# First stage by pairs of chunks: transposes of two chunks together, one exponential for four images, its scale and shift on VectorE

## The chip, the core and the metric

The kernel runs on one core of a Trainium2 chip. The time is the device time of one execution in microseconds, and comparisons are made between medians of several executions. Five engines work side by side and wait for each other by semaphores: TensorE (PE in the profile; its weight loads are PEld), VectorE (DVE), ScalarE (ACT), GpSimd (POOL) and SyncE (SP), which issues the DMAs.

## The reference

An image is 32x32 positions by 128 channels, and there are 32 images. The reference first adds a layer of the log of products of exponentials, with weights of their own for each position, and then an attention over the positions of each image:

```python
    B, V, H, CIN, S = (32, 32, 32, 128, 128)
    log_w = jax.nn.log_softmax(jnp.log(accumulators), axis=2)
    xs = jnp.transpose(x, (1, 2, 0, 3))
    x_max = jnp.max(xs, axis=-1, keepdims=True)
    w_max = jnp.max(log_w, axis=2, keepdims=True)
    prod = jnp.einsum('vhbk,vhks->vhbs', jnp.exp(xs - x_max), jnp.exp(log_w - w_max))
    out_scopes_first = jnp.log(prod) + x_max + w_max
    ...
    x = x + _L0_conv_ref(_gn(x), L0_conv_accumulators)
    x = x + _L1_conv_ref(_gn(x), L1_conv_global_feat, L1_conv_pos, ...)
```

`_gn` is a group norm: for each image and group of four channels it takes off the mean and divides by the deviation. The accumulators are 1024 matrices of 128x128, one for each position: 64 MB, which have to be read once. The second layer (attention over 1024 positions for each of the 32 images) is not touched by the change.

## The kernel before

X holds all images in SBUF, channels on the partitions, as [128, 32 images, 1024 positions]. The group norm is kept as a scale RS and a shift NB for each channel and image, so that the exponential of the normed input is `exp(RS * x + NB)`.

The first stage goes through 64 chunks (NCH) of 16 positions (CP). For each chunk SP loads the weights of its 16 positions (1 MB) into one of four slots of Wt (WS = 4); the load of chunk c waits until the products of chunk c-4 are done (L298). Eight chunks (GCH) make a group of 128 positions, for which ET holds the exponentials of all 32 images; ET has two halves, one read by the products of this group and one filled for the next.

What one chunk needs, engine by engine:

- **PE** runs `sums(c)` (4 matmuls with ones, L1174, which sum the weights over the channels), `transposes(c-2)` (4 transposes of 128x128, L1195) and `products(c)` (16 matmuls, L1184). In the profile each such matmul shows twice. `sums` and `products` use a quarter of the array's columns each, four side by side ("128*32"); transposes use the whole array ("128*128").
- **ACT** runs `exps` (L492): four exponentials of 128x128, one for each of four images of the next group, whose instruction applies RS and NB; and `logs(c)` (L500), one logarithm of products and sums together into LL. LL has two buffers, so that `logs(c)` waits for the transposes of chunk c-2.
- **POOL** runs `difference(c)` (L408): log of the products less log of the sums, 128x512, both operands in SBUF.
- **DVE** runs `add_logs(c)` (L850), which adds the transposed result from PSUM into X, and, once a quarter of the positions is complete (from chunk 16 on), two pieces of the statistics for the next group norm (`piece`, L751).

Every engine works through its own instructions in the order of the program; a wait at the head holds up all that is behind it. The sums and products of chunk c write PSUM buffer c % 2, so `sums(c)` waits for `logs(c-2)`. What follows the first stage (the second group norm from L867 on, spilling images, then attention) starts when the last chunk is added.

Of the kernel before, what the change touches and what calls it, by code (L numbers as in the profile page):

```python
# [9 lines left out]
ALU = mybir.AluOpType  # L10
ACT = mybir.ActivationFunctionType
# [3 lines left out]
B = 32  # L15
# [14 lines left out]
NCH = NPOS // CP  # L30
GP = 128
GCH = GP // CP
NGR = NPOS // GP
WS = 4
LOADS = 16
# [2 lines left out]
NS = 12  # L38
# [26 lines left out]
def build(nc, x, acc, adj_w, aff_w, aff_b, ln_g, ln_b, out, norm_rows, factor_rows):  # L65
    ctx = ExitStack()
    with ctx:
        def sem(name):
            return ctx.enter_context(nc.semaphore(name))

        def sb(name, shape, dt=F32, c=ctx):
            return c.enter_context(nc.sbuf_tensor(name, shape, dt))

        X = sb("X", [P, B, NPOS])
# [10 lines left out]
        RS = sb("RS", [P, B])  # L85
        NB = sb("NB", [P, B])
# [23 lines left out]
        ET = sb("ET", [P, 2, B, GP], c=l0)  # L110
# [58 lines left out]
        stat_steps = sem("stat_steps")  # L169
        stat_sums = sem("stat_sums")  # L170
        stat_roots = sem("stat_roots")
        exps_ready = sem("exps_ready")
        products_ready = sem("products_ready")
        logs_ready = sem("logs_ready")
# [303 lines left out]
        def _(act):  # L478
# [4 lines left out]
            def roots(i):  # L483
                _, lo, hi = BATCHES[i]
                act.wait_ge(stat_steps, NS * i + 8)
                act.activation(yr[:, lo:hi], vv[:, lo:hi], ACT.Ln).then_inc(stat_roots, 1)
                act.wait_ge(stat_roots, 2 * i + 1)
                act.activation(yr[:, lo:hi], yr[:, lo:hi], ACT.Exp, scale=-0.5).then_inc(stat_roots, 1)

            def exps(g, images):  # L490
                for b in images:
                    act.activation(ET[:, g % 2, b, :], X[:, b, g * GP:(g + 1) * GP], ACT.Exp,  # L492
                                   bias=NB[:, b:b + 1], scale=RS[:, b:b + 1]).then_inc(exps_ready, 1)

            def logs(c):
                act.wait_ge(products_ready, c + 1)
                if c >= 2:
                    act.wait_ge(transposed, c - 1)
                u = c % 2
                act.activation(LL[:, u, :, :], PS[:, 2 * u:2 * u + 2, :], ACT.Ln).then_inc(logs_ready, 1)  # L500
# [26 lines left out]
            for i in range(3):  # L527
# [6 lines left out]
                    statistics(1)  # L534
                act.wait_ge(stat_steps, NS * (i + 1))
                exps(0, range(*BATCHES[i][1:]))
            per = B // GCH
            for c in range(NCH):
                g, i = divmod(c, GCH)
                if g + 1 < NGR:  # L540
                    if i == 0 and g:
                        act.wait_ge(products_ready, GCH * g)
                    exps(g + 1, range(i * per, (i + 1) * per))
                logs(c)

            def token_squares(b):
                if b == 0:
                    act.wait_ge(stat_steps, 4 * NS)
                elif b == 1:
                    act.wait_ge(spilled[0], 16)  # L550
                    act.wait_ge(away_read, 1)
                else:
                    if b == BATCHES[3][2]:
                        act.wait_ge(stat_steps, 5 * NS)
                    act.wait_ge(nT_ready, b - 1)
                    act.wait_ge(values_made, 2 * (b - 1))
                if b == B - AWAY:
                    act.wait_ge(returned, 16 * AWAY)
                act.activation(ZT[b % 2], X[:, place(b), :], ACT.Square, bias=NB[:, b:b + 1], scale=RS[:, b:b + 1])\
                    .then_inc(sq_ready, 1)  # L560
# [174 lines left out]
        def _(dve):  # L735
# [13 lines left out]
            def piece(turn, m, b):  # L749
                w = NPOS // PIECES[turn]  # L750
                return dve.bn_stats(st[:, b, m, :], X[:, b, m * w:(m + 1) * w])  # L751
# [16 lines left out]
            def batch_sums(i):  # L768
                _, lo, hi = BATCHES[i]
                dve.wait_ge(stat_pieces, i + 1)  # L770
                if i in (1, 2):

                    dve.wait_ge(act_steps, 5 * ACT_UPTO[i])
                if i:
                    dve.wait_ge(stat_sums, 2 * i)
                dve.tensor_reduce(gsum[:, lo:hi], parts(i)[:, :, :, :, 1], AX.XY, ALU.add).then_inc(stat_steps, 1)
# [23 lines left out]
            def batch_variances(i):  # L800
                _, lo, hi = BATCHES[i]
                dve.wait_ge(stat_sums, 2 * i + 2)
                dve.tensor_scalar(vv[:, lo:hi], sums_of(i)[:, B + lo:B + hi], 1.0 / (NPOS * GC), GN_EPS, ALU.mult, ALU.add)\
                    .then_inc(stat_steps, 1)

            def batch_scales(i):
                _, lo, hi = BATCHES[i]
                at = NS * i
                v, y, a = vv[:, lo:hi], yr[:, lo:hi], gvar[:, lo:hi]
                dve.wait_ge(stat_roots, 2 * i + 2)  # L810

                dve.scalar_tensor_tensor(out=a, in0=v, scalar=-0.5, in1=y, op0=ALU.mult, op1=ALU.mult)\
                    .then_inc(stat_steps, 1)
                dve.wait_ge(stat_steps, at + 9)
                dve.tensor_tensor(a, a, y, ALU.mult).then_inc(stat_steps, 1)
                dve.wait_ge(stat_steps, at + 10)
                dve.scalar_tensor_tensor(out=RS[:, lo:hi], in0=a, scalar=1.5, in1=y, op0=ALU.add, op1=ALU.mult)\
                    .then_inc(stat_steps, 1)
                dve.wait_ge(stat_steps, at + 11)
                dve.scalar_tensor_tensor(out=NB[:, lo:hi], in0=mean[:, lo:hi], scalar=-1.0, in1=RS[:, lo:hi],  # L820
                                         op0=ALU.mult, op1=ALU.mult).then_inc(stat_steps, 1)
# [23 lines left out]
            per = NCH // PIECES[1]  # L845
            ipc = B // per
            def add_logs(c):
                dve.wait_ge(transposed, c + 1)
                xc = X[:, :, c * CP:(c + 1) * CP].rearrange("p b (q j) -> p b q j", j=CJ)
                dve.tensor_tensor(xc, TR[c % 2].rearrange("p (j q b) -> p b q j", j=CJ, q=Q), xc, ALU.add)\  # L850
                    .then_inc(x_added, 1)
                m, i = divmod(c, per)
                if m:
                    if i == 0:
                        dve.wait_ge(x_added, per * m)
                    for b in range(i * ipc, (i + 1) * ipc):
                        piece(1, m - 1, b)

            for c in range(NCH - 1):
                add_logs(c)  # L860

            def last_pieces(lo, hi):
                for b in range(lo, hi):
# [282 lines left out]
        def _(pe):  # L1146
# [21 lines left out]
            def sums(c):  # L1168
                u, slot = c % 2, c % WS
                pe.wait_ge(weights_loaded[slot], 16 * (c // WS + 1))  # L1170
                if c >= 2:
                    pe.wait_ge(logs_ready, c - 1)
                for q in range(Q):
                    pe.matmul(PS[32 * q:32 * q + 32, 2 * u + 1, :], ones[:, :],  # L1174
                              Wt[:, slot, q * CJ:(q + 1) * CJ, :].rearrange("k i s -> k (i s)"), start=True, stop=True)

            def products(c):
                u, slot = c % 2, c % WS
                g, i = divmod(c, GCH)
                if i == 0:  # L1180
                    pe.wait_ge(exps_ready, B * (g + 1))
                for j in range(CJ):
                    for q in range(Q):
                        last = pe.matmul(PS[32 * q:32 * q + 32, 2 * u, j * C:(j + 1) * C],  # L1184
                                         ET[:, g % 2, :, i * CP + q * CJ + j], Wt[:, slot, q * CJ + j, :],
                                         start=True, stop=True)
                last.then_inc(products_ready, 1)

            def transposes(c):
                u = c % 2  # L1190
                pe.wait_ge(diff_ready, c + 1)
                if c >= 2:
                    pe.wait_ge(x_added, c - 1)
                for j in range(CJ):
                    last = pe.transpose(TR[u][:, j * C:(j + 1) * C], LL[:, u, 0, j * C:(j + 1) * C], ident[:, :])  # L1195
                last.then_inc(transposed, 1)

            for c in range(NCH + 2):
                if c < NCH:
                    sums(c)  # L1200
                if c >= 2:
                    transposes(c - 2)
                if c < NCH:
                    products(c)

            def three(out_, lh, ll, rh, rl, start=True, stop=True):
                pe.matmul(out_, lh, rh, start=start, stop=False)  # L1207
# [243 lines left out]
```

## Time and profile before

| | us |
|---|---|
| median of 3 runs | 1120.37 |
| lowest and highest run | 1118.96, 1120.86 |
| span of the profiled execution, first to last instruction | 1118.2 |
| first weights' sums to the last add of the first stage | 52.15 to 224.70 |

The profiled execution is known by its span alone; a run's time has some 2 us around such a span (1120.37 less 1118.2 is 2.2). The views below give starts and durations in us from the span's start; an instruction's duration is longer than the distance to the next one where the engine overlaps them. "DMA share" is the mean busy share of the 16 DMA engines.

### The profile page before, as it was taken

The numbers are of one execution on the slowest core, as the hardware profiler recorded it, in microseconds if no ns is written. First come the engines' busy times: TensorE is split into PE (matmuls) and PEld (weight loads), VectorE is DVE, ScalarE is ACT, GpSimd is POOL, SyncE is SP. The second block draws the span as 40 slices with busy tenths as digits, with TensorE's granted clock in tenths as the row PEclk, the third lists the DMA queues.
The fourth block names the chain that finished last, engine by engine and source line by source line (L and its number), as shares of the span: only waits on it lengthen the run. The fifth ranks groups of instructions, "written<-read, shape, count | busy, mean of one in ns | idle before, by whom it ended". The sixth has DMA issues, their size and how long they took to land.

```text
span 1118.2 us, 19802 instructions
## 1 busy us (share of the span) xinstructions
PE 1034.9 (93%) x7144; PEld 784.9 (70%) x7144; DVE 804.3 (72%) x1385; ACT 911.4 (82%) x1703; POOL 536.2 (48%) x267
## 2 busy tenths in 40 slices
PE   1199999968999999999999999999999999999994
PEld 0055555546887877777777777777777788777772
DVE  7723555578777777777777777777777777777776
ACT  1699999538888888888888888888888888888784
POOL 0044455503355555555555555555555555555543
PEclk9999999969999999999999999999999999999998
DMA  8989999730122222222322222223222222222213
GB/s 358 397 330 403 411 404 406 312 151 19 57 77 77 77 76 77 76 76 76 105 104 96 101 107 96 95 80 100 86 77 77 76 76 76 77 77 77 76 57 115
DMA packets 33421, 159.13 MB, mean 142 GB/s; under 512 B 4268, under 2 KB 4904, under 8 KB 23080
## 3 DMA queue, kind: packets, MB, share of 16 engines
q1 hardware_dynamic: 33320, 157.82, 37.1%
q8 instruction: 59, 0.97, 0.4%
q14 instruction: 42, 0.34, 0.1%
HBM read 136.97 MB, written 20.83 MB: 141 GB/s over the span
## 4 chain that ended last, share of the span: by engine, by line
PE 84%; DMA 7%; DVE 4%; ACT 1%; issue 1%; POOL 1%; SPq 1%; POOLq 0%; ACTq 0%; DVEq 0%
PE PS L1207 22%; PE PS L1208 21%; PE PS L1209 21%; PE PS L1225 5%; DMA Wt<-acc 4%; PE PS L1184 4%; PE PS L1174 4%; PE PS L1219 2%; PE PS L1195 2%; DMA X<-x 2%; DVE st L751 2%; PE PS L1213 2%; DMA NU<-factor_rows 0%; SPq L294 0%; PE PS L1240 0%
## 5 line engine op out<-in xcount | busy, mean ns | idle before, releaser
L928 DVE TENSOR_TENSOR Pl<-PS,Ph 128x512 fp32r<-128x512 f32 x512 | 348.1, 690 | 183.6 <-ACT PS L603 178.7
L602 ACT ACTIVATE Ph<-PS 128x512 fp32r<-128x512 f32 x384 | 235.0, 612 | 94.8 <-PE PS L1209 92.1
L603 ACT ACTIVATE PS<-PS 128x512 f32<-128x512 f32 x512 | 305.7, 611 | 7.9 <-PE PS L1209 7.9
L1207 PE MATMUL PS<-Ph,hh 128*128 128x512 f32 x512 | 206.4, 403 | 0.3 <-DVE Pl L928 0.3
L1208 PE MATMUL PS<-Pl,hh 128*128 128x512 f32 x512 | 200.0, 391 | 0.0
L1207 PE MATMUL PS<-uTh,nTh 128*128 128x512 f32 x512 | 199.9, 390 | 0.0
L1209 PE MATMUL PS<-uTh,nTl 128*128 128x512 f32 x512 | 199.6, 390 | 0.0
L1208 PE MATMUL PS<-uTl,nTh 128*128 128x512 f32 x512 | 199.6, 390 | 0.0
L1209 PE MATMUL PS<-Ph,hl 128*128 128x512 f32 x512 | 199.5, 390 | 0.0
L425 POOL TENSOR_TENSOR hl<-X,hh 128x1024 fp32r<-128x1024 f32 (+1 forms) x33 | 77.2, 2339 | 195.4 <-ACT hh L587 169.1
L408 POOL TENSOR_TENSOR LL<-LL 128x512 f32<-128x512 f32 x64 | 82.6, 1290 | 137.5 <-ACT LL L500 137.5
L1207 PEld LDWEIGHTS PS<-Ph,hh 128*128 128x128 f32 x512 | 96.2, 188 | 46.7 <-issue 25.9
L450 POOL TENSOR_TENSOR X<-X 128x1024 f32<-128x1024 f32 x31 | 74.4, 2400 | 102.0 <-DVE X L948 102.0
L850 DVE TENSOR_TENSOR X<-PS,X 128x512 f32<-128x512 f32 x64 | 44.3, 692 | 95.7 <-PE PS L1195 95.7
L1207 PEld LDWEIGHTS PS<-uTh,nTh 128*128 128x128 f32 x512 | 96.2, 188 | 20.8
L1209 PEld LDWEIGHTS PS<-Ph,hl 128*128 128x128 f32 x512 | 96.1, 188 | 20.5
L1209 PEld LDWEIGHTS PS<-uTh,nTl 128*128 128x128 f32 x512 | 96.1, 188 | 20.5
L1208 PEld LDWEIGHTS PS<-uTl,nTh 128*128 128x128 f32 x512 | 96.1, 188 | 20.3
L1208 PEld LDWEIGHTS PS<-Pl,hh 128*128 128x128 f32 x512 | 96.3, 188 | 17.5
L492 ACT ACTIVATE ET<-X,NB,RS 128x128 f32<-128x128 f32 x256 | 104.3, 483 | 1.7 <-DVE NB L820 1.7
L442 POOL TENSOR_TENSOR X<-X 128x1024 f32<-128x1024 f32 (+1 forms) x32 | 76.8, 2401 | 43.5 <-DMA NU<-factor_rows 42.1
L926 DVE CAST Ph<-PS 128x512 fp32r<-128x512 f32 x128 | 87.4, 683 | 3.0 <-ACT PS L603 3.0
(136 smaller groups left out, 1595.5 us busy)
## 6 DMA issues: line engine op xcount, KB each, us to landing
Wt<-acc SPq DMA_DIRECT2D x64, 1024.0 KB, 7.5
out<-X SPq DMA_DIRECT2D x38, 512.0 KB, 2.6
X<-x SPq DMA_DIRECT2D x16, 1024.0 KB, 19.7
SQ<-norm_rows SPq DMA_DIRECT2D x31, 512.0 KB, 3.7
X<-factor_rows SPq DMA_DIRECT2D x31, 512.0 KB, 4.1
NU<-factor_rows SPq DMA_DIRECT2D x31, 512.0 KB, 5.0
X<-out SPq DMA_DIRECT2D x7, 512.0 KB, 5.8
out<-X SPq DMA_DIRECT2D x2, 256.0 KB, 2.4
```

The lines of the kernel that those rows point to most:

```text
L408: pool.tensor_tensor(LL[:, c % 2, 0, :], LL[:, c % 2, 0, :], LL[:, c % 2, 1, :], ALU.subtract)\
L425: return pool.tensor_tensor(hl_.rearrange("p t c -> p (t c)"), hf_, hh_.rearrange("p t c -> p (t c)").bitcast(F32), ALU.subtract)
L442: pool.tensor_tensor(fac_of(b), out_of(b), fac_of(b), ALU.mult).then_inc(output_weighted, 1)
L450: pool.tensor_tensor(xv, xv, out_of(b), ALU.add).then_inc(residual_added, 1)
L492: act.activation(ET[:, g % 2, b, :], X[:, b, g * GP:(g + 1) * GP], ACT.Exp, bias=NB[:, b:b + 1], scale=RS[:, b:b + 1]).then_inc(exps_ready, 1)
L602: act.activation(Ph[:, g % RING, :], sl, ACT.Exp, scale=SHARP)
L603: act.activation(sl, sl, ACT.Exp, scale=SHARP).then_inc(weights_ready, 1)
L926: dve.tensor_copy(Ph[:, r, :], SL[r]).then_inc(weights_cast, 1)
L928: dve.tensor_tensor(Pl[:, r, :], SL[r], Ph[:, r, :].bitcast(F32), ALU.subtract)\
L1207: pe.matmul(out_, lh, rh, start=start, stop=False)
L1208: pe.matmul(out_, lh, rl, start=False, stop=False)
L1209: return pe.matmul(out_, ll, rh, start=False, stop=stop)
```

## The change

The loops of the first stage go over pairs of chunks. PE runs sums, products, sums of the pair, then the transposes of both chunks of the pair before, then the second products. ACT no longer applies RS and NB: VectorE writes `RS * x + NB` into ET, one instruction of 128x128 for each image (`shifts`, counted by the semaphore `shifted`), and ACT takes the exponential of four images in place with one instruction of 128x512 (`exps_of`). On VectorE the shifts of a pair stand ahead of the adds and pieces of the pair before.

```diff
+            def exps_of(c):
                 g, i = divmod(c, GCH)
...
+                act.wait_ge(shifted, (c + 1) * IPC)
+                images = ET[:, (g + 1) % 2, i * IPC:(i + 1) * IPC, :]
+                act.activation(images, images, ACT.Exp).then_inc(exps_ready, IPC)
+
+            for c in range(0, NCH, 2):
+                if c < NCH - GCH:
+                    exps_of(c)
+                    exps_of(c + 1)
                 logs(c)
+                logs(c + 1)
...
+            def shifts(c):
+                g, i = divmod(c, GCH)
+                if i == 0 and g:
+                    dve.wait_ge(products_ready, GCH * g)
+                for b in range(i * IPC, (i + 1) * IPC):
+                    dve.tensor_scalar(ET[:, (g + 1) % 2, b, :], X[:, b, (g + 1) * GP:(g + 2) * GP], RS[:, b:b + 1],
+                                      NB[:, b:b + 1], ALU.mult, ALU.add).then_inc(shifted, 1)
+
+            dve.wait_ge(stat_steps, NS * 3)
+            for c in range(0, NCH, 2):
+                if c < NCH - GCH:
+                    shifts(c)
+                    shifts(c + 1)
+                if c:
+                    add_logs(c - 2)
+                    add_logs(c - 1)
+                    pieces_of(c - 2)
+                    pieces_of(c - 1)
+            add_logs(NCH - 2)
+            pieces_of(NCH - 2)
+            pieces_of(NCH - 1)
...
-            for c in range(NCH + 2):
-                if c < NCH:
-                    sums(c)
-                if c >= 2:
+            for c in range(0, NCH, 2):
+                sums(c)
+                products(c)
+                sums(c + 1)
+                if c:
                     transposes(c - 2)
-                if c < NCH:
-                    products(c)
+                    transposes(c - 1)
+                products(c + 1)
+            transposes(NCH - 2)
+            transposes(NCH - 1)
```

VectorE before the change, from the last step of the first statistics (NB) into the stage; L850 is an add, L751 a piece, and in brackets stand the semaphores that an instruction waits for:

```order
L820 SCALAR_TENSOR_TENSOR NB<-mean,RS 128x8 [waits stat_steps]
L850 TENSOR_TENSOR X<-PS,X 128x32x16 [waits transposed] x17
L751 BN_STATS st<-X 128x6 [waits x_added]
L751 BN_STATS st<-X 128x6
L850 TENSOR_TENSOR X<-PS,X 128x32x16 [waits transposed]
```

VectorE after the change, from the pair of chunks 16 and 17 on; L872 is a shift, L856 an add, L757 a piece:

```order
L872 TENSOR_SCALAR ET<-X,RS,NB 128x128 [waits products_ready]
L872 TENSOR_SCALAR ET<-X,RS,NB 128x128 x7
L856 TENSOR_TENSOR X<-PS,X 128x32x16 [waits transposed] x2
L872 TENSOR_SCALAR ET<-X,RS,NB 128x128 x8
L856 TENSOR_TENSOR X<-PS,X 128x32x16 [waits transposed] x2
L757 BN_STATS st<-X 128x6 [waits x_added]
L757 BN_STATS st<-X 128x6 x3
```

Eight shifts have come in ahead of two adds and four pieces, and the shifts of the next pair stand behind these adds, and so behind the transposes that the adds wait for. On ACT the exponentials wait for `shifted`, which they didn't before, and `logs` stand behind them.

PE before the change, two chunks from the fifth on:

```order
L1174 MATMUL PS<-Wt,ones 32x512 [waits logs_ready,weights_loaded0]
L1174 MATMUL PS<-Wt,ones 32x512 x3
L1195 MATMUL PS<-ident,LL 128x128 [waits x_added,diff_ready]
L1195 MATMUL PS<-ident,LL 128x128 x3
L1184 MATMUL PS<-Wt,ET 32x128 x16
L1174 MATMUL PS<-Wt,ones 32x512 [waits logs_ready,weights_loaded1]
```

PE after the change, at the same place (L1201 sums, L1222 transposes, L1211 products):

```order
L1201 MATMUL PS<-Wt,ones 32x512 [waits logs_ready,weights_loaded0]
L1201 MATMUL PS<-Wt,ones 32x512 x3
L1211 MATMUL PS<-Wt,ET 32x128 x16
L1201 MATMUL PS<-Wt,ones 32x512 [waits logs_ready,weights_loaded1]
L1201 MATMUL PS<-Wt,ones 32x512 x3
L1222 MATMUL PS<-ident,LL 128x128 [waits x_added,diff_ready]
L1222 MATMUL PS<-ident,LL 128x128 x3
L1222 MATMUL PS<-ident,LL 128x128 [waits x_added,diff_ready]
L1222 MATMUL PS<-ident,LL 128x128 x3
L1211 MATMUL PS<-Wt,ET 32x128 x16
```

The products of the even chunk have moved ahead of all transposes, and eight transposes follow the sums of the odd chunk; PE goes from quarter columns to the whole array and back once for two chunks, where it did so twice.

## Rows read from the trace of the kernel before

**Rows 1.** The page: its span, and the granted clock of TensorE in 40 slices.
```profile
span 1118.2 us, 19802 instructions
...
PEclk9999999969999999999999999999999999999998
```

**Rows 2.** Busy time of the engines in four stretches of the first stage.
```profile
core 0: us, PE busy (x) PEld busy (x) DVE busy (x) ACT busy (x) POOL busy (x), PEclk, DMA share, GB/s
66.11:97.14 31.03, 30.00 (x536) 17.55 (x531) 8.30 (x12) 29.87 (x61) 15.48 (x13) 1.00 0.99 389
97.14:200.68 103.54, 100.94 (x1769) 58.39 (x1765) 52.18 (x115) 100.03 (x201) 51.61 (x41) 1.00 1.01 408
200.68:218.17 17.49, 17.49 (x316) 10.22 (x312) 9.46 (x22) 7.42 (x8) 9.04 (x8) 1.00 0.92 381
```

**Rows 3.** Waits from 61 to 218 us: total us, times, longest.
```profile
PEld PS L1174 <- DMA Wt<-acc: 5.6, 8, 1.3
```

**Rows 4.** Timeline, one chunk: start us, us, engine, line, operation, tiles, [idle before].
```profile
198.20 1.04 PE L1174 MATMUL PS<-Wt,ones 128*32 128x512 f32 x8
198.45 1.02 ACT L500 ACTIVATE LL<-PS 128x1024 f32<-128x1024 f32 x1
...
199.17 0.66 PE L1195 MATMUL PS<-ident,LL 128*128 128x128 f32 x4
199.37 1.64 ACT L492 ACTIVATE ET<-X,NB,RS 128x128 f32<-128x128 f32 x4
199.55 1.30 POOL L408 TENSOR_TENSOR LL<-LL 128x512 f32<-128x512 f32 x1 [1.18 <-ACT LL L500]
199.75 1.10 PE L1184 MATMUL PS<-Wt,ET 128*32 128x128 f32 x32
199.86 0.69 DVE L850 TENSOR_TENSOR X<-PS,X 128x512 f32<-128x512 f32 x1 [1.13 <-PE PS L1195]
200.47 0.74 DVE L751 BATCH_NORM_STATS2 st<-X 128x6 f32<-128x256 f32 x2
```

**Rows 5.** Timeline, last chunks of the first stage.
```profile
215.69 1.03 PE L1174 MATMUL PS<-Wt,ones 128*32 128x512 f32 x8
...
215.94 1.03 ACT L500 ACTIVATE LL<-PS 128x1024 f32<-128x1024 f32 x1 [1.46 <-PE PS L1184]
...
218.17 1.04 PE L1174 MATMUL PS<-Wt,ones 128*32 128x512 f32 x8
```

**Rows 6.** Timeline of VectorE: three instructions from SBUF to SBUF.
```profile
4.78 0.29 DVE L738 TENSOR_SCALAR bB<-ident,bcol 128x128 f32<-128x128 f32 x1 [4.78 <-DMA gcol<-ln_g]
4.99 0.22 DVE L739 CAST Whi<-adj_sb 128x128 fp32r<-128x128 f32 x1
...
244.18 0.81 DVE L883 TENSOR_SCALAR X<-X,RS,NB 128x1024 f32<-128x1024 f32 x1
```

**Rows 7.** Groups by line and shape: busy us, mean ns, idle before.
```profile
L636 ACT ACTIVATE nTh<-SQ 128x512 fp32r<-128x512 f32 x1 | 0.6, 630 | 4.3 <-DVE SQ L957 4.3
```

**Rows 8.** Timeline near the end: VectorE and GpSimd, both on SBUF.
```profile
1104.65 1.23 DVE L948 SCALAR_TENSOR_TENSOR X<-X 128x1024 f32<-128x1024 f32 x1 [4.77 <-ACT X L632]
1104.69 2.32 POOL L442 TENSOR_TENSOR X<-X 128x512 f32<-128x512 f32 x1 [1.34 <-DMA SQ<-factor_rows]
...
1105.80 0.68 DVE L984 TENSOR_TENSOR X<-X,PS 128x512 f32<-128x512 f32 x1
...
1108.31 2.34 POOL L450 TENSOR_TENSOR X<-X 128x1024 f32<-128x1024 f32 x1
...
1108.58 2.62 DVE L995 TENSOR_TENSOR X<-X,SQ 128x512 f32<-128x512 f32 x1
...
1112.80 0.69 DVE L1001 TENSOR_TENSOR X<-X 128x512 f32<-128x512 f32 x1
```

**Rows 9.** Busy time at the first stage's end.
```profile
220.00:224.00 4.00, 2.14 (x40) 1.43 (x32) 2.54 (x6) 1.02 (x1) 2.08 (x2) 1.00 0.00 0
224.00:228.00 4.00, 0.59 (x2) 0.50 (x2) 3.86 (x12) 0.00 (x0) 0.00 (x0) 0.50 0.62 247
```

More of the change, by code:

```diff
@@ L32 @@
 GCH = GP // CP
+IPC = B // GCH
 NGR = NPOS // GP
@@ L171, in build @@
         stat_roots = sem("stat_roots")
+        shifted = sem("shifted")
         exps_ready = sem("exps_ready")
@@ L536, in _ @@
                 exps(0, range(*BATCHES[i][1:]))
-            per = B // GCH
-            for c in range(NCH):
+            def exps_of(c):
                 g, i = divmod(c, GCH)
[L540 to L543, printed above, removed]
+                act.wait_ge(shifted, (c + 1) * IPC)
[5 more added lines that the diff above has]
+                    exps_of(c + 1)
                 logs(c)
+                logs(c + 1)
             def token_squares(b):
@@ L851, in add_logs, with pieces_of @@
                     .then_inc(x_added, 1)
+            def pieces_of(c):
                 m, i = divmod(c, per)
@@ L857, in add_logs @@
                         piece(1, m - 1, b)
-            for c in range(NCH - 1):
-                add_logs(c)
+            def shifts(c):
[18 more added lines that the diff above has]
+            pieces_of(NCH - 1)
             def last_pieces(lo, hi):
```

## Prediction

> **What bounds the kernel now.** I read the page first, for the clock [rows 1], then the first stage by stretches, since the change touches nothing else. From 97.14 to 200.68 us (sums of chunk 16 to sums of chunk 56, 40 chunks) PE is busy 100.9 and ACT 100.0 of 103.5 us, and the 16 DMA engines are busy all the time, at 408 GB/s [rows 2]. So three things stand at their limit at once, and the reader should see which of them the change leaves there. One chunk takes 2.48 us where nothing is late, for instance from 198.20 to 200.68: on PE 0.97 to the transposes, 0.58 to the products, 0.93 to the next sums; on ACT 1.64 of exponentials and the logarithm [rows 4]. In the last eight chunks ACT has no exponentials and sits idle 1.46 us in each, and the chunk still takes 2.48 (215.69 to 218.17) [rows 5]: ACT alone isn't the bound. On average a chunk takes 103.54/40 = 2.59 us, more than PE's 2.48, because now and then the weights come late: PE's loads waited 8 times for them, 5.6 us in all [rows 3]. A chunk is 1.05 MB, and 1.05 MB at 408 GB/s is 2.57 us. The weights' transfer is thus the true bound of the stage, PE a hair below it, and a late chunk is never made good. VectorE (52.2 of 103.5 us) and GpSimd (51.6) have room [rows 2].
>
> **The change part by part.** *PE.* Two of four switches between quarter columns and the whole array go. Four transposes start 0.97 after the sums and hold PE 0.58; the saving is at most some 0.15 us a chunk, so that a pair takes between 4.96 (nothing saved) and about 4.67 us. Either is below the 5.18 at which the weights come in pairs (2 x 2.59), and the weights come no sooner: four slots, the DMA engines full. Worth on the path: nothing, while the transfer is the bound.
>
> *ACT.* Per pair eight exponentials (2 x 1.64) become two of 128x512. No row has that; a 128x512 copy from SBUF took 0.63 us [rows 7]. ACT falls from 4.96 to some 3.3 us a pair. That is off the path for the same reason.
>
> *VectorE.* Per pair it gets eight `tensor_scalar` of 128x128 with two scalars by pointer. The nearest row has the same shape and one such scalar: 0.29 us, the next instruction 0.21 after it started; the cast behind it, without a scalar, took 0.22 [rows 6]. The second scalar costs between nothing and the 0.07 by which these two differ: 0.21 to 0.28 apart, of which I take 0.25, because the 1024-element form with two scalars has a large fixed part too (0.81 us, where 128 elements with one took 0.29) [rows 6]. Eight take 2.0 us. Two adds are 2 x 0.61 = 1.22, four pieces (two took 0.74) about 1.40 [rows 4]. VectorE's round is then 4.62 us a pair, still under 5.18 if it never waits.
>
> *It will wait.* Near the kernel's end the profile shows what happens when VectorE and GpSimd both work on SBUF [rows 8]. GpSimd's 128x512 started 0.04 after a VectorE instruction with two operands in SBUF and took 2.32 us, where the same shape takes 1.30 [rows 4]: it stood still until VectorE had read. And VectorE's 128x512 `tensor_tensor`, started 0.27 into a GpSimd instruction, took 2.62 us, where the same form takes 0.69: it ended 0.55 after GpSimd did, so it stood still until about 0.14 before GpSimd's end. Each blocks the other nearly to its end. Are shifts such instructions? They read one tensor, but 1024 elements in 0.81 us, where a `tensor_tensor` takes 0.69 for 512, says that they fetch two elements at a time [rows 6, 8]. No row shows one beside a GpSimd instruction. The Trainium skill, "SBUF — State Buffer", section "Who interferes with whom", says that `tensor_scalar` in its faster two-port mode needs the port pair that GpSimd uses, that the one which issues second is blocked for the other's whole instruction, and that VectorE instructions with at most one SBUF input outside these modes don't contend. The trace agrees for two inputs, in both directions; by that page the shifts belong to the same class and the sum is the one below, while with two-operand instructions alone it would be nothing (the first rival). Adds and pieces read one tensor from SBUF; beside them the difference took its usual 1.30 [rows 4].
>
> *One pair, from the end of its eight shifts* (chunks 18 to 55, with pieces). The last shift ends 0.1 later, the exponential takes 0.63, and the difference of the even chunk starts 1.10 after its logarithm [rows 4]: 1.82. It holds the port to 1.82 + 1.30 - 0.14 = 2.98. VectorE does adds and pieces until 2.62, so its first shift waits 0.36. The odd chunk's difference (its logarithm follows directly) is ready at about 2.84 and queued behind; it takes the port when the first shift lets go, near 3.20, and keeps it 1.16, so the second shift waits from 3.24 to 4.36, 1.12 us. Then the rest run. A round is 4.62 + 0.36 + 1.12 = 6.10 us. Behind the waiting shift stand the others, the exponentials that ACT waits for, and on ACT behind these the two logarithms, for which PE's sums and GpSimd's differences wait: the delay reaches PE in full. At 0.21 or 0.28 a shift the round is 5.78 or 6.34. If VectorE keeps the port through all eight shifts, the odd difference waits instead, and the round goes through it: shifts 2.0, difference 1.30, transposes 0.58, add 0.61, pieces 1.40, some 0.1 of handing over: 5.99. That lies inside. I take 6.10, as GpSimd's instruction in rows 8 resumed (2.32 - 1.30 = 1.02 after 1104.69) before VectorE's next started at 1105.80.
>
> *Sum, against the profiled execution.* 19 pairs with pieces: 19 x (6.10 - 5.18) = +17.5. Seven pairs before them, without pieces (chunks 4 to 17): shifts 2.0, adds 1.22 and two waits of about 1.0 and 1.1 make 5.4, where chunks 4 to 16 took 31.03/6 = 5.17 [rows 2]: +1.6. The last eight chunks begin with all four slots full and go at PE's 4.67 a pair at best, seven chunk steps in 16.4 instead of 17.5: -1.0. The last products stand behind eight transposes instead of four (+0.6), but two pieces now come ahead of the last add, which waits anyway (-0.7): nothing. Together +18.1, a span of 1118.2 + 18.1 = 1136.3 [rows 1]. The median of the runs is 2.2 above the profiled span, so 1138.5, rounded to 1138. With the round's ends (5.78 and 6.34) 19 x 0.60 to 19 x 1.16 give +12 to +24, with other terms a likeliest range of 1130 to 1146.
>
> **Rivals.** *The shifts cost nothing on the path* (not slower). If short shifts and the difference don't block each other, or the differences fall into the adds and pieces, VectorE's round is 4.62, under 5.18, and the weights set the pace as before. For it: VectorE has room, and no row shows a `tensor_scalar` blocked. Against it: rows 8, and that both differences come just when the next shifts are due. It decides from the round at 5.18, so at waits under 0.56 us a pair. PE, ACT and VectorE then all wait for the transfer: 1120, within 1.5. Chance 0.17. A part of the block (waits of 0.7 to 1.0 us) gives 1123 to 1130: 0.08.
>
> *The freed engines make up for late weights* (faster). At most the 5.6 us that PE waited could come back [rows 3]: 1115 to 1118. Against it: the DMA engines are full throughout [rows 2], so nothing lets the transfer run ahead. Chance 0.05.
>
> *The clock falls as well.* In a round of 6.10 PE works 4.67 and stands some 1.4 us in one piece. PE's clock was granted in full, 2.4 GHz, through the stage [rows 2]; at its end, when PE was busy 2.14 of 4 us and then 0.59, it went to half, 1.2 GHz [rows 9]. If the new gaps suffice, sums, products and transposes take twice as long while it lasts: a pair at half clock is 9.3 instead of 6.10, and every third of 26 pairs gives +28 more: about 1166. Against it: three quarters of PE's time stay busy. Chance 0.08.
>
> **How the numbers follow.** Forecast 0.62, rivals 0.17, 0.08, 0.05 and 0.08. The range leaves out the clock case, the gains and the tails of the forecast, and reaches down to the unchanged case: 1119 to 1147. A change within 0.2% (2.2 us) can't be told from none here, so the no-cost case counts as same. Faster 0.05, same 0.17, slower 0.78.
>
> **What would show it.** Right: in the first stage some shifts of about 1.4 us among others of 0.3, or differences well over 1.30; a pair near 6.1 from sums to sums; DMA share in the stage down to 0.85; ACT idle for DVE before L543. Wrong: shifts all near 0.35 and differences at 1.30 while they overlap, with the DMA share still at 1.0; then the first rival holds. A shift pitch far from 0.25 moves the round by eight times the difference. A granted clock of half in the stage means the last rival.

## The result, and the profile after

The changed kernel took 1136.39 us (median of 4 runs, 1133.38 to 1136.63) beside 1120.02 before on the same chip: a ratio of 1.0138, with a 95% interval of 1.012 to 1.0156. By this ratio it is 15.5 us (13.4 to 17.5) slower; the two medians lie 16.4 apart. Forecast: 1138 us, in a range of 1119 to 1147.

The page of the changed kernel, its span and TensorE's granted clock [rows 1]:

```profile
span 1134.5 us, 19914 instructions
...
PEclk9999999979999999999999999999999999999998
```

The span is 16.3 us longer, and the clock was not lost. All of it is in the first stage: behind the last add the rest took 893.8 us (1134.5 less 240.68, the add's start), before it was 894.2. Busy time in the three stretches that answer to [rows 2], from the sums of chunk 4 to those of 16, of 56 and of 63:

```profile
core 0: us, PE busy (x) PEld busy (x) DVE busy (x) ACT busy (x) POOL busy (x), PEclk, DMA share, GB/s
66.05:99.22 33.17, 29.27 (x536) 18.63 (x529) 32.85 (x63) 18.85 (x25) 15.51 (x13) 1.00 0.99 389
99.22:216.20 116.98, 97.42 (x1760) 62.26 (x1761) 116.46 (x274) 61.95 (x81) 50.84 (x41) 1.00 0.98 364
216.20:233.87 17.67, 16.55 (x304) 10.61 (x304) 8.54 (x21) 6.99 (x7) 9.99 (x8) 1.00 0.88 321
```

The middle 40 chunks took 116.98 us instead of 103.54, and now VectorE is busy all the time (116.46), while PE has 19.6 us of idle time and ScalarE 55. A pair takes 116.98/20 = 5.85 us instead of 5.18. The weights come at 364 GB/s instead of 408, yet the share of busy DMA engines reads 0.98: it does not tell a full transfer from one that has less to do.

Waits from 61 to 218 us (total, times, longest), where before PE's loads waited 5.6 us for weights [rows 3]:

```profile
ACT ET L543 <- DVE ET L872: 68.7, 52, 2.4
...
PE PS L1201 <- ACT LL L502: 22.0, 24, 1.0
...
PEld PS L1201 <- DMA Wt<-acc: 2.3, 4, 0.8
```

ScalarE waits for shifts, PE for ScalarE's logarithms, and almost nothing for weights any more. The chain that ended last has VectorE's shifts in it, 6% of the span. One pair, as the timeline has it:

```profile
139.78 2.54 POOL L410 TENSOR_TENSOR LL<-LL 128x512 f32<-128x512 f32 x2 [3.34 <-ACT LL L502]
...
139.85 1.07 PE L1201 MATMUL PS<-Wt,ones 128*32 128x512 f32 x8 [1.01 <-ACT LL L502]
...
140.49 3.45 DVE L872 TENSOR_SCALAR ET<-X,RS,NB 128x128 f32<-128x128 f32 x8
...
143.01 0.63 ACT L543 ACTIVATE ET<-ET 128x512 f32<-128x512 f32 x1 [2.39 <-DVE ET L872]
...
143.86 1.28 DVE L856 TENSOR_TENSOR X<-PS,X 128x512 f32<-128x512 f32 x2
144.04 0.64 ACT L543 ACTIVATE ET<-ET 128x512 f32<-128x512 f32 x1 [0.39 <-DVE ET L872]
144.57 1.93 ACT L502 ACTIVATE LL<-PS 128x1024 f32<-128x1024 f32 x2
145.06 1.39 DVE L757 BATCH_NORM_STATS2 st<-X 128x6 f32<-128x256 f32 x4
145.66 2.52 POOL L410 TENSOR_TENSOR LL<-LL 128x512 f32<-128x512 f32 x2 [3.34 <-ACT LL L502]
```

The first eight shifts start at 140.49, the next eight at 146.37: a round of 5.88 us. Eight shifts take 3.45 us instead of 7 x 0.256 + 0.336 = 2.13. The same stretch cut finer, and all shifts and differences by length (ns, min/median/max):

```profile
139.78 1.30 POOL L410 TENSOR_TENSOR LL<-LL 128x512 f32<-128x512 f32 x1 [3.34 <-ACT LL L502]
...
140.49 0.68 DVE L872 TENSOR_SCALAR ET<-X,RS,NB 128x128 f32<-128x128 f32 x1
```

```profile
141.03 1.29 POOL L410 TENSOR_TENSOR LL<-LL 128x512 f32<-128x512 f32 x1
...
141.08 2.09 DVE L872 TENSOR_SCALAR ET<-X,RS,NB 128x128 f32<-128x128 f32 x4
```

```profile
L872 DVE TENSOR_SCALAR ET<-X,RS,NB x224: 329/336/1472, 53.9 to 214.1; 128x128 f32<-128x128 f32 x112
L410 POOL TENSOR_TENSOR LL<-LL x64: 1267/1289/1347, 60.2 to 238.2; 128x512 f32<-128x512 f32 x64
```

The first shift is held up by the first difference, which ends at 141.08 (139.78 + 1.30): a shift takes 0.34 undisturbed, this one 0.68, and it ends 0.09 after the difference (140.49 + 0.68 = 141.17). The second difference starts at 141.03, so it comes between two shifts that stand back to back, and the second shift waits for it: four shifts from 141.08 take 2.09 us, and the last three go through undisturbed, 0.26 apart, so the first of these took about 1.3. The differences are hardly stretched.

### The profile page after: what moved, and what is told of

It is laid out like the page before. It is cut to its first block, busy times and chain, and to the rows that moved or that the text cites. A ratio compares the mean times of both kernels' runs of the same rounds, so it can differ in the third digit from the quotient of the medians.

```text
span 1134.5 us, 19914 instructions
## 1 busy us (share of the span) xinstructions
PE 1029.6 (91%) x7144; PEld 790.7 (70%) x7144; DVE 896.9 (79%) x1609; ACT 858.9 (76%) x1535; POOL 535.6 (47%) x267
## 4 chain that ended last, share of the span: by engine, by line
PE 75%; DVE 15%; DMA 4%; ACT 2%; issue 2%; POOL 1%; SPq 1%; DVEq 0%; ACTq 0%; POOLq 0%
PE PS L1237 21%; PE PS L1238 21%; PE PS L1239 21%; DVE ET L872 6%; PE PS L1255 5%; DVE st L757 4%; PE PS L1249 2%; DVE X L856 2%; DMA X<-x 2%; PE PS L1243 2%; DMA Wt<-acc 1%; PE PS L1201 1%; PE PS L1211 1%; PE PS L1222 1%; ACT LL L502 0%
## 5 line engine op out<-in xcount | busy, mean ns | idle before, releaser
L872 DVE TENSOR_SCALAR ET<-X,RS,NB 128x128 f32<-128x128 f32 x224 | 99.8, 515 | 0.4 <-PE PS L1211 0.2
L1201 PE MATMUL PS<-Wt,ones 128*32 128x512 f32 x512 | 70.0, 612 | 24.5 <-ACT LL L502 22.0
## 6 DMA issues: line engine op xcount, KB each, us to landing
X<-x SPq DMA_DIRECT2D x16, 1024.0 KB, 19.6
```

The source lines that it names most:

```text
L872: dve.tensor_scalar(ET[:, (g + 1) % 2, b, :], X[:, b, (g + 1) * GP:(g + 2) * GP], RS[:, b:b + 1], NB[:, b:b + 1], ALU.mult, ALU.add).then_ ...
```

## The experiments

Eleven kernels. Theory: shifts and differences keep each other from the SBUF port. Rivals: the order by pairs itself, the longer way through VectorE, the weights' transfer. Under "middle" stands the time from the sums of chunk 16 to those of chunk 56 (103.54 before, 116.98 after), read from the first matmul of each. The median of the kernel before was 1121.07 beside the first four, 1121.21 beside the next four, 1120.73 beside the last three.

### 1. ScalarE applies scale and shift again (act_scales)

```
 def exps_of(c):
-    act.wait_ge(shifted, (c + 1) * IPC)
-    images = ET[:, (g + 1) % 2, i * IPC:(i + 1) * IPC, :]
-    act.activation(images, images, ACT.Exp).then_inc(exps_ready, IPC)
+    if i == 0 and g:
+        act.wait_ge(products_ready, GCH * g)
+    exps(g + 1, range(i * IPC, (i + 1) * IPC))
...
-    shifts(c)
-    shifts(c + 1)
```

> The change with one part undone: ScalarE applies scale and shift again, image by image (eight exponentials of 128x128 a pair), VectorE has no shifts; the order by pairs on PE, ScalarE and VectorE stays. Theory (shifts and differences block each other on the SBUF port): the whole loss goes with the shifts, the weights' transfer sets the pace again at 5.18 us a pair, 1118 to 1122 us (the tail of the order by pairs may leave +1.0). Rival order (PE's late transposes, the products behind eight of them, cost the time): 1132 to 1138. Rival chain or VectorE's plain extra work: 1118 to 1122 as well, it is told apart by the next two kernels.

1126.88 us, ratio 1.0056 (1.0036 to 1.0076): 6.3 us slower than before by the ratio, 5.8 by the medians, where none were expected. Middle 107.79. The shifts thus bring some 9 of the 15.5 us, and the order by pairs costs something of its own. Waits from 61 to 218 us:

```profile
PEld PS L1198 <- DMA Wt<-acc: 15.7, 24, 1.9
PE PS L1198 <- DMA Wt<-acc: 9.2, 11, 1.6
```

PE's loads waited 15.7 us for weights, where before they waited 5.6. The loads' issues on the DMA queue of SP show why:

```profile
153.16 0.33 SPq L301 DMA_DIRECT2D Wt<-acc  x1
...
155.36 0.33 SPq L301 DMA_DIRECT2D Wt<-acc  x1
...
158.35 0.33 SPq L301 DMA_DIRECT2D Wt<-acc  x1
...
160.32 0.33 SPq L301 DMA_DIRECT2D Wt<-acc  x1
```

A load is issued when a chunk's products end. With one chunk's products ahead of the transposes and the other's behind them, issues come 2.0 to 3.0 us apart in turn. Over chunks 16 to 55 the median time from an issue to the sums that use it is 8.62 us for even chunks and 7.46 for odd ones (7.56 and 7.69 before), and a load lands 7.9 us after its issue (median of 64). So the odd chunk's weights have no slack. Experiment 7 tests this, and experiment 2 shows that the uneven issues alone are not all of it.

### 2. Shifts that read the bias from PSUM (psum_bias)

```
+NBP = W1[:, 0:B]
+dve.tensor_copy(NBP, NB[:, :]).then_inc(bias_copied, 1)
...
-dve.tensor_scalar(ET[:, (g + 1) % 2, b, :], X[:, b, (g + 1) * GP:(g + 2) * GP], RS[:, b:b + 1],
-                  NB[:, b:b + 1], ALU.mult, ALU.add).then_inc(shifted, 1)
+dve.scalar_tensor_tensor(out=ET[:, (g + 1) % 2, b, :], in0=X[:, b, (g + 1) * GP:(g + 2) * GP],
+                         scalar=RS[:, b:b + 1], in1=NBP[:, b:b + 1].broadcast_to([P, GP]),
+                         op0=ALU.mult, op1=ALU.add).then_inc(shifted, 1)
```

> The change with its shifts in another form: scalar_tensor_tensor, the scale by pointer, the bias as a second tensor, one column of PSUM spread over 128 elements; one tensor from SBUF, one element at a time. Same number of instructions at the same places, each somewhat longer by itself (0.29 to 0.40 us, apart 0.25 to 0.34). Theory: these don't take the port that the differences use; no shift is far over the others' length, the differences stay at 1.30, VectorE's round is 8 x 0.25 to 0.34 + 1.22 + 1.31 = 4.5 to 5.25, so the transfer (5.18) decides: 1119 to 1123 us. Rival chain or plain work (VectorE's extra work and the longer way from shift to sums, whatever the port): 1136 or above, as the shifts get no shorter.

1124.25 us, ratio 1.0027 (1.0004 to 1.0051); middle 103.96. All shifts by length, then a stretch of the timeline in which five of them start during a difference:

```profile
L873 DVE SCALAR_TENSOR_TENSOR ET<-X,RS,PS x224: 328/342/348, 54.0 to 198.8; 128x128 f32<-128x128 f32 x112
```

```profile
154.65 2.14 DVE L873 SCALAR_TENSOR_TENSOR ET<-X,RS,PS 128x128 f32<-128x128 f32 x8
...
154.74 1.28 POOL L411 TENSOR_TENSOR LL<-LL 128x512 f32<-128x512 f32 x1
```

This decides. The instruction stands at the same places, takes the same time undisturbed (342 beside 336 ns) and comes at the same pitch from start to start ((2.14 - 0.34)/7 = 0.257 us); what differs is its form and where it reads the bias, from PSUM instead of SBUF. The run doesn't part these two. Beside a difference it is never over 348 ns, the change's shift up to 1472. The Trainium skill, "SBUF — State Buffer", section "Who interferes with whom", says that VectorE instructions with at most one SBUF input outside the two-port modes do not contend with GpSimd, and that `tensor_scalar` in such a mode does; the two runs agree with both halves (348 and 1472 ns). That the change's shift ran in such a mode is taken from its waits; no run shows the mode itself.

This run has the order by pairs too, and its loads are issued as unevenly as those of experiment 1 (medians of 1.9 and 3.2 us apart in turn in both). Yet its middle is only 0.4 us above the kernel before, at 405 GB/s, where that of experiment 1 is 4.3 above, at 388. Experiment 1, then this one:

```profile
98.94:206.73 107.79, 99.10 (x1768) 61.55 (x1761) 49.84 (x115) 101.02 (x201) 51.07 (x41) 1.00 0.99 388
```

```profile
96.95:200.91 103.96, 98.88 (x1768) 61.27 (x1761) 90.95 (x275) 65.02 (x81) 51.08 (x41) 1.00 1.01 405
```

ScalarE is busy 101.02 us of the one and 65.02 of the other. So uneven issues cost the middle little while ScalarE has room, and with the eight exponentials on ScalarE they cost 4 us. That ScalarE makes the difference, and not VectorE's other work, is argued and not shown.

### 3. Transposes that don't wait for the difference (loose_difference)

```
-pool.tensor_tensor(LL[:, c % 2, 0, :], LL[:, c % 2, 0, :], LL[:, c % 2, 1, :], ALU.subtract)
+pool.tensor_tensor(LL[:, c % 2, 1, :], LL[:, c % 2, 0, :], LL[:, c % 2, 1, :], ALU.subtract)
...
-pe.wait_ge(diff_ready, c + 1)
+pe.wait_ge(logs_ready if c < NCH - 2 else diff_ready, c + 1)
```

> The change, with the transposes let go right after the logarithm instead of after GpSimd's difference: the difference is still computed at its place, but written over its second operand and used by nobody, so the output lacks the subtraction. ScalarE's logarithms wait for it two chunks later. Theory: the port is fought for as before, a pair stays at 5.6 to 6.1 us and the time at 1128 to 1140. Rival chain (the way shifts, exponential, products, logarithm, difference, transposes, add is too long for the round): it is shorter by about 1.4 us, so 1118 to 1122.

1136.14 us, ratio 1.0126 (1.0087 to 1.0165); middle 116.49. Nothing was gained by a way that is shorter by the whole difference, and the shifts are as long as in the change:

```profile
L873 DVE TENSOR_SCALAR ET<-X,RS,NB x224: 328/337/1476, 53.7 to 213.8; 128x128 f32<-128x128 f32 x112
```

The length of the way from shift to add does not set the round; what GpSimd does at the same time does.

### 4. The shifts in the order of before (shifts_by_chunk)

```
-for c in range(0, NCH, 2):
+for c in range(NCH):
     if c < NCH - GCH:
         exps_of(c)
-        exps_of(c + 1)
     logs(c)
-    logs(c + 1)
...
     if c < NCH - GCH:
         shifts(c)
-        shifts(c + 1)
-    if c:
+    if c >= 2:
         add_logs(c - 2)
-        add_logs(c - 1)
         pieces_of(c - 2)
-        pieces_of(c - 1)
...
-for c in range(0, NCH, 2):
-    sums(c)
-    products(c)
-    sums(c + 1)
-    if c:
-        transposes(c - 2)
-        transposes(c - 1)
-    products(c + 1)
+for c in range(NCH + 2):
+    if c < NCH:
+        sums(c)
+    if c >= 2:
+        transposes(c - 2)
+    if c < NCH:
+        products(c)
```

> The change with the order by pairs undone on PE, ScalarE and VectorE: four shifts, one exponential of 128x512, one logarithm, one add and two pieces a chunk, PE in the order of before. Theory: VectorE's round is 1.0 + 0.61 + 0.66 = 2.27 us a chunk plus what the port takes: one wait of about 1.0 a chunk where the difference falls between the shifts gives 3.2 a chunk at most, none gives 2.59; so 1122 to 1145 us, with shifts of about 1.3 us among others of 0.33 if it is over 1125. Rival order (the order by pairs costs the time): 1118 to 1122.

1121.23 us, ratio 1.0008 (0.9985 to 1.0032); middle 101.64. The loss is gone, though the same shifts and differences are made. They miss each other:

```profile
151.08 1.10 DVE L870 TENSOR_SCALAR ET<-X,RS,NB 128x128 f32<-128x128 f32 x4
...
151.99 1.36 POOL L410 TENSOR_TENSOR LL<-LL 128x512 f32<-128x512 f32 x1 [1.59 <-ACT LL L502]
...
153.57 1.10 DVE L870 TENSOR_SCALAR ET<-X,RS,NB 128x128 f32<-128x128 f32 x4
```

The difference starts on the last shift, loses 0.06 us by it, and ends at 153.35, 0.22 before the next shifts. No shift from 60 to 200 us took over 478 ns. Of the theory's range this is the lower end; the rival of the order expected the same time, for another reason (experiment 2 has the order by pairs and no fight, and took 3 us more, not 15). So the two causes need each other: the shifts cost nothing at a place where no difference runs, and the order by pairs puts two differences where the next shifts are due.

### 5. Half of the weights on the kernel before (before_half_loads)

```
+n = CP if ch < WS else CP // 2
-sp.dma_start(Wt[:, ch % WS, :, :], acc[ch, :, :].rearrange("k (i s) -> k i s", s=C))
+sp.dma_start(Wt[:, ch % WS, 0:n, :], acc[ch, :, 0:n * C].rearrange("k (i s) -> k i s", s=C))
...
```

> The kernel before, with half of each chunk's weights loaded from chunk 4 on (the other half of the slot keeps the chunk before, so the output is of wrong weights); all other work as it was. If the weights' transfer is the bound of the stage before, as the prediction says (2.59 us a chunk), PE's and ScalarE's own 2.48 takes its place: 40 chunks of the middle in 99.2 to 100.5 instead of 103.5 us, and the whole at 1113 to 1116. If the transfer is not the bound: 1119 to 1121.

1115.67 us, ratio 0.9953 (0.9937 to 0.997). The windows of the middle:

```profile
96.65:195.95 99.30, 99.30 (x1769) 59.10 (x1764) 52.20 (x115) 99.30 (x201) 51.81 (x41) 1.00 0.66 214
```

99.30/40 = 2.48 us a chunk, PE and ScalarE both busy without a gap. So the transfer was the bound of the kernel before (2.59), and PE's and ScalarE's 2.48 stood close behind, as the prediction read it.

### 6. Half of the weights on the change (after_half_loads)

The same edit on the changed kernel.

> The changed kernel with the same half loads (output of wrong weights). Theory: VectorE's round with its waits for the port (5.85 us a pair) bounds it, the transfer has nothing to do with it: the middle 40 chunks stay at 115 to 118 us, the whole at 1132 to 1137. Rival transfer (the order by pairs frees the weights' slots late, so that the loads are short): 1122 or less.

1135.13 us, ratio 1.0124 (1.0108 to 1.0141); middle and last stretch:

```profile
99.85:216.37 116.52, 97.16 (x1760) 62.35 (x1761) 116.52 (x273) 61.80 (x81) 50.76 (x41) 1.00 0.57 183
216.37:232.11 15.74, 15.74 (x304) 10.49 (x308) 8.54 (x21) 6.98 (x7) 9.23 (x8) 1.00 0.54 170
```

The middle takes the time of the change (116.98) at half its bytes: the transfer no longer bounds it, VectorE does, busy 116.52 of 116.52. The last chunks show PE's own pair in the new order: seven steps in 15.74, 4.50 us a pair, a little less than the 4.67 that was estimated.

### 7. Half of the weights on the order by pairs (act_scales_half_loads)

The same edit on the kernel of experiment 1.

> The order by pairs without the shifts (ScalarE applies scale and shift image by image), with half loads (output of wrong weights). With full loads this order took 5.8 us more than before. If those come from weights that land late (loads of the odd chunk are issued nearer to their use): 1112 to 1117, PE waits for no weights, a pair at ScalarE's 4.96 to 5.05. If PE's order itself costs them (products behind eight transposes, ScalarE's logarithms behind eight exponentials): 1122 to 1127.

1116.98 us, ratio 0.9966 (0.9952 to 0.998); middle 100.88, no wait for weights. With full loads this order took 5.8 us more than before, with half loads 1.3 more (1116.98 beside 1115.67). So about 4.5 of the 5.8 were weights that came late. The middle stays at ScalarE's pace (100.88/20 = 5.04 a pair).

### 8. The logarithms ahead of the exponentials (logs_first)

```
+logs(c)
+logs(c + 1)
 if c < NCH - GCH:
     exps_of(c)
     exps_of(c + 1)
-logs(c)
-logs(c + 1)
```

> The changed kernel with one thing turned round on ScalarE: the two logarithms of a pair stand ahead of the two exponentials of the next group's images instead of behind them, so no logarithm, and no difference behind it, waits for shifts. Theory: the differences come when the shifts of the next pair are due because the logarithms stand behind the exponentials that wait for the shifts; freed of that they can run beside adds and pieces, so a pair falls below 5.85, to 5.2 to 5.6, and the whole to 1121 to 1131. If the clash comes from VectorE's load alone (8 shifts, 2 adds, 4 pieces beside two differences have no room in any order): 5.8 or more, 1134 to 1140.

1130.29 us, ratio 1.0072 (1.005 to 1.0094); middle 110.38, 5.52 a pair. Some 6 of the 15.5 us are undone: the mean of the shifts from 100 to 200 us is 445 ns instead of 518, the longest still 1358.

```profile
L872 DVE TENSOR_SCALAR ET<-X,RS,NB x224: 329/338/1358, 53.9 to 208.6; 128x128 f32<-128x128 f32 x112
```

That the logarithms stood behind exponentials that wait for shifts was part of why the two meet; two differences a pair in one piece still meet eight shifts in one piece.

### 9. PSUM bias and half of the weights (psum_bias_half_loads)

Experiment 2 with the edit of experiment 5.

> The change with shifts that read their bias from PSUM (same length as the change's undisturbed shifts, 0.34 us, 0.257 apart, none blocked in the run above) and with half loads (output of wrong weights). Beside the change with half loads, 5.83 us a pair and 1135.1, this takes away only the fight for the port. Theory: VectorE's round without waits, 2.06 + 1.22 + 1.32 = 4.6, or PE's own 4.50 (as in the last eight chunks of the runs with half loads), a pair at 4.6 to 5.0, the whole at 1105 to 1113. If the longer way through VectorE counts for itself: a pair over 5.4, over 1122.

1110.73 us, ratio 0.9904 (0.9881 to 0.9926); middle 98.29, 4.91 a pair, where the change with half loads needs 5.83. With the transfer out of the way the fight for the port alone costs 1135.13 - 1110.73 = 24.4 us; with full loads about 12 (1136.39 - 1124.25), because the transfer hides the rest. The pair is still 0.3 above VectorE's plain 4.6: VectorE is busy 90.81 of 98.29 us and waits now and then for transposes.

```profile
94.75:193.04 98.29, 96.64 (x1769) 62.20 (x1761) 90.81 (x274) 64.16 (x80) 51.07 (x41) 1.00 0.68 219
```

### 10. Half a difference (half_difference)

```
-pool.tensor_tensor(LL[:, c % 2, 0, :], LL[:, c % 2, 0, :], LL[:, c % 2, 1, :], ALU.subtract)
+pool.tensor_tensor(LL[:, c % 2, 0, 0:HD], LL[:, c % 2, 0, 0:HD], LL[:, c % 2, 1, 0:HD], ALU.subtract)
...
```

on the kernel of experiment 6, HD = 256 of 512 columns.

> The changed kernel with half loads, and with GpSimd's difference on 256 of the 512 columns only (output of wrong weights, and half of the subtraction is missing). The shifts are the change's own. Theory: GpSimd holds the port for some 0.65 us less each time, the first difference is over before the shifts start, the second stops a shift for about 0.35 to 0.5: a pair at 4.9 to 5.1 instead of 5.83, the whole at 1111 to 1118. If the shifts are slow beside GpSimd for a reason that doesn't go with the difference's length: 5.6 or more, over 1128.

1114.46 us, ratio 0.9941 (0.992 to 0.9962); middle 102.27, 5.11 a pair, a hair above what was expected. The wait goes with the length of the difference: that went from 1.29 to 0.77 us (means), the longest shift from 1473 to 906 ns, so 0.52 us off the one took 0.57 off the other.

```profile
L875 DVE TENSOR_SCALAR ET<-X,RS,NB x224: 328/335/906, 53.9 to 194.7; 128x128 f32<-128x128 f32 x112
```

### 11. By chunk, with the last pieces behind the last add (by_chunk_last_add)

```
 pieces_of(NCH - 2)
-pieces_of(NCH - 1)
...
 add_logs(NCH - 1)
+pieces_of(NCH - 1)
```

on the kernel of experiment 4.

> The best version that the runs point to: the shifts on VectorE and one exponential for four images, in the order of before, chunk by chunk, with the last chunk's pieces behind the last add. No shift should be stopped (0.34 each, differences near 1.35), PE's own pace or the weights decide (2.48 to 2.57 a chunk): 1117 to 1121, so the same as before or up to 0.3% less; the freed time of ScalarE is worth nothing else.

1119.71 us (12 runs), ratio 0.9995 (0.998 to 1.001): the same as before. The sums of chunk 63 to the last add take 5.85 us, as before (5.84), where experiment 4 took 6.26. The pieces are not what makes this difference: in experiment 4 the last add waits for the last four transposes, which took 1.07 us at a granted clock of 0.54 on average, and here 0.66 at 1.00, after TensorE had stood idle 1.8 us in both. ScalarE has 36.6 of 103 us idle in the middle, and it buys nothing:

```profile
97.47:200.45 102.98, 101.07 (x1768) 57.88 (x1764) 93.19 (x275) 66.34 (x80) 53.81 (x41) 1.00 1.01 409
```

## Why the prediction was right, and where its steps were off

**The bound.** Shown: the transfer set the kernel before (experiment 5), and at half the bytes PE and ScalarE took over at 2.48 us.

**The wait for the port.** Shown by experiments 2, 3 and 10: without the shared port it goes, with a shorter way from shift to add it stays, and it shrinks with the difference. The mechanism was put rightly in both halves: the first shift waits for the even chunk's difference, and GpSimd takes the port again behind the first shift, so that the second waits nearly a whole difference. Sizes: the waits came out at about 0.32 and 0.99 us instead of 0.36 and 1.12 (from the starts of shifts in the steady pairs: the second 0.575 behind the first, the third 1.245 behind the second, 0.256 each without a wait), the pitch of a shift at 0.256 where 0.25 was taken, four pieces at 1.31 where 1.40 was taken. A round took 5.87 us, not 6.10.

**The sum.** Terms in us, as put and as read from the profiled run:

| term | put | measured |
|---|---|---|
| chunks with pieces (sums 16 to 56; 20 pairs, put as 19) | +17.5 | +13.4 (116.98 - 103.54) |
| chunks without pieces (sums 4 to 16; 6 pairs, put as 7) | +1.6 | +2.1 (33.17 - 31.03) |
| last eight chunks (sums 56 to 63) | -1.0 | +0.2 (17.67 - 17.49) |
| tail, to the last add | 0 | +1.0 (6.81 - 5.84) |
| sum | +18.1 | +16.7, of a span longer by 16.3 |

The forecast was 1.6 us above the median, and that it came so near is in part luck: the first term was 4.1 too high, by the round, and the other three together 2.7 too low. Two sums of the prediction don't come out either: 2.0, 1.22 and the two waits make 5.3 for a pair without pieces and not 5.4 (+1.1 instead of +1.6), and 19 x 0.60 to 19 x 1.16 is +11 to +22 and not +12 to +24. The measured time lies inside the range either way.

**The last eight chunks.** This step failed. The prediction had them begin "with all four slots full" and go at PE's pace. PE could: 4.50 us a pair with half loads. But the slots were not full; PE was busy 16.55 of 17.67 us and waited for weights again at the end. At the sums of chunk 56 (216.20) only that chunk's weights had landed; those of 57 landed 0.2 us later and those of 58 3.5 later, and from chunk 61 on the sums started within 0.1 of the landing. A slot is loaded only when its chunk's products are done, so the slow stage had laid hardly any weights by.

**The tail.** This step failed too, by 1.0 us. It took two more pieces ahead of the last add as free, because the add waits anyway. The last transposes and the last add, before and after:

```profile
223.32 0.66 PE L1195 MATMUL PS<-ident,LL 128*128 128x128 f32 x4 [1.79 <-POOL LL L408]
...
224.01 0.69 DVE L850 TENSOR_TENSOR X<-PS,X 128x512 f32<-128x512 f32 x1 [1.09 <-PE PS L1195]
```

```profile
239.37 1.40 DVE L757 BATCH_NORM_STATS2 st<-X 128x6 f32<-128x256 f32 x4
...
239.49 0.66 PE L1222 MATMUL PS<-ident,LL 128*128 128x128 f32 x4 [0.77 <-POOL LL L410]
240.68 0.67 DVE L856 TENSOR_TENSOR X<-PS,X 128x512 f32<-128x512 f32 x1
```

From the sums of chunk 63 to the last transposes it is 5.62 us (239.49 - 233.87) instead of 5.15 (223.32 - 218.17): 0.47 for the longer way, which had been put at 0.6. And the last add starts 1.19 after these transposes instead of 0.69: it no longer waits for them but stands behind four pieces that end at 240.77, which costs 0.50 where nothing was put. Of the 0.7 that was set against the longer way, for pieces gone from behind the last add, at most 0.4 shows there (893.8 us instead of 894.2).

**PE's order worth nothing.** Wrong, and hidden by the larger loss. The prediction weighed how long PE works on a pair, and not when it lets go of the weights' slots. The order by pairs costs 6.3 us (4.0 to 8.5) where ScalarE keeps its eight exponentials, most of it late weights (experiments 1 and 7), and about 3 where ScalarE is freed and no shift is blocked (experiment 2); in the change the round of 5.87 gives the weights time, so this cost does not show (2.3 us of waits for weights).

**The rivals.** That the shifts cost nothing would have needed differences at another place; by chunk they are there, and it is what came (1121). The gain of freed engines did not come even there: 0.9995 (0.998 to 1.001). The granted clock stayed at 1.00, the level of 2.4 GHz, in the stage, with PE busy 97.42 of 116.98 us.

**What would show it.** Shifts near 1.4 us among others of 0.3, and ScalarE idle for VectorE before L543, came as put. The DMA share of 0.85 did not: it stayed at 0.98 at 364 GB/s. The bytes per second, not the share, showed that the transfer had room.

## What to carry to other kernels

Before work moves to VectorE, look at what GpSimd does at that moment, not only at the idle share: here 224 shifts cost 12 us more than the same number that read one operand from PSUM, and nothing that the runs could tell where the differences missed them. Where a load is released by an instruction, its place in the engine's order counts as much as the engine's total: two chunks grouped together make their releases uneven, and the later one's load comes late although no engine's work has changed. And a freed engine is worth nothing behind a bound that stays: by chunk, ScalarE's idle third bought nothing while all bytes were loaded, and with half of them the change with undisturbed shifts came 5 us below the kernel before with half of them (1110.73 beside 1115.67). What it may buy is slack: by pairs, the run with ScalarE freed kept the transfer at 405 GB/s, the run without at 388 (experiments 2 and 1).

## What was not expected of the hardware

- For 128x128 from SBUF to SBUF, the `tensor_scalar` with two scalars by pointer (336 ns, 0.256 us apart) was hardly faster than the `scalar_tensor_tensor` with one scalar and a PSUM operand (342 ns, 0.257 apart). The form that fights for the port bought nothing at this size.
- A run of back-to-back VectorE instructions does not keep GpSimd off the port: the second difference started 0.14 us before the first shift ended (141.03 beside 141.17), with seven shifts queued, and lost at most 0.06 of its 1.29 us.
- The DMA engines' busy share was 0.98 at 364 GB/s, where half the bytes changed the time by 1 us, and 1.01 at 408 GB/s, where the transfer was the bound. At half the bytes, 183 to 219 GB/s, it read 0.57 to 0.68.
